# The bias products of a second cross-attention, issued in the fifth step of a recurrent scan instead of after its last key part

## The chip, the cores and the metric

One Trainium2 chip, one NeuronCore of it. The metric is device time of the whole kernel in microseconds (us), the median of several executions. Engines are called PE (TensorE), DVE (VectorE), ACT (ScalarE), POOL (GpSimd) and SP (SyncE, which here only issues DMAs). Each engine works through its own list of instructions in order; semaphores tie the lists together.

## The reference

The input x is 4 sequences of 256 tokens of 256 numbers. It passes four layers: a recurrent block (RWKV: token shift, mixes, projections, a scan over time with an 8x8 state in each of 32 heads, a group norm, an output projection, and a channel mix), an audio-style cross-attention with 16 heads, a second recurrent block, and last a block with two cross-attentions and an MLP. The part that matters here is one cross-attention of the last block, and the scan of the second recurrent block:

```python
def step(s, rkvw):                                  # scan of a recurrent block, over time
    r_t, k_t, v_t, w_t = rkvw
    a = k_t[:, :, :, None] * v_t[:, :, None, :]
    out = jnp.einsum('bhk,bhkd->bhd', r_t, u * a + s)
    return (a + w_t[:, :, :, None] * s, out)
...
kh = (kv_in @ wk + bk).reshape(b, t, H, K)          # H = 16 heads of K = 128
vh = (kv_in @ wv + bv).reshape(b, t, H, K)
kh = jnp.concatenate([kh, jnp.broadcast_to(bias_k, (b, 1, H, K))], axis=1)
vh = jnp.concatenate([vh, jnp.broadcast_to(bias_v, (b, 1, H, K))], axis=1)
weights = jax.nn.softmax(jnp.einsum('bqhk,bthk->bhqt', qh, kh) / scale, axis=-1)
ctx = jnp.einsum('bhqt,bthk->bqhk', weights, vh).reshape(b, q_len, H * K)
return ctx @ wo + bo
```

The value bias bv and the additional value row bias_v of each head reach the output only through wo. The kernel therefore multiplies them by wo ahead of time (16 heads, 128 rows of wo each) and keeps the result, 32 rows of 256 numbers, for the end of each cross-attention.

## The kernel before

Everything between the layers stays on the chip. A recurrent block is `rwkv(li)` on each engine (li is 0 or 1), and its scan is cut into S = 8 steps, one for each row k of the 8x8 states. Per step, DVE makes an outer product (L1487), the scan itself (L1478) and a product with the readout vector (`readout`, L1495); ACT makes the inputs of the next step (`scan_inputs`, L1103 and L1104). The products of the steps are added up in two ways: POOL issues a DMA that adds one product into AS (L1869, six of them, for steps 1 to 5 and a bonus term; AS is the memory of XNT), and at the end PE adds AS and the last two products, MK[0] and MK[1], in banks 4 to 7 (`add_rows_up`, L676).

Into the scan of each recurrent block are woven the keys of the first cross-attention of the last block, 16 heads in 32 key parts, 16 in each scan. A key part is two 128x128x512 matmuls in the program (L610, four PE instructions in the trace), a copy with bias by ACT (`key_out`, L1069) and a store by SP (L450). KEY_STEPS[1] = (2, 2, 2, 2, 2, 3, 3, 0) says how many of them belong to each step of the second scan. `key_part` waits until the part two before it has been copied out, since the parts alternate between two banks; and ACT takes the parts of step k only behind `scan_inputs(k + 1)`, which waits for scan k of DVE. The parts of the second scan are numbered 16 to 31 here; 24 and 25 are those of the fifth step (k = 4).

The bias products are `bias_products(a, bank)` on PE (L599; 16 matmuls in the program, 32 instructions in the trace) and `bias_rows(a, bank)` on ACT (one copy to WAUX, L1074); a is 0 for the first and 1 for the second cross-attention. They wait for the transfers of `load_aux(a)` (L469, L470) and for `part_biases(a)` on POOL (L1855, L1856). Those of a = 1 stand behind the last key part, in bank 7. As `add_rows_up` writes banks 4 to 7, PE waits at L709 for the copy (waux_out of 2) ahead of it.

After `add_rows_up`, ACT and DVE copy the four banks to AS (L1147, L1528), SP turns the layout (`from_scan`, L457), and PE goes on with the group norm (L721, L728) and the output projection.

Of the kernel before, what the change touches and what calls it, by code (L numbers as in the profile page):

```python
# [48 lines left out]
def build_program(nc, x_in, ctx_in, mask_in, prev_in, s0_in, const_in, wrk_in, vec_in, veca_in,  # L49
                  w1l_in, w3_in, wv_in, rows_in, bv_in, biasv_in, fc1_in, fc2_in, out):  # L50
    with ExitStack() as stack:
# [149 lines left out]
        def key_parts(li, k):  # L201
            first = KEYS_A * li + sum(KEY_STEPS[li][:k])
            return range(first, first + KEY_STEPS[li][k])
# [345 lines left out]
        def _(pe):  # L549
# [34 lines left out]
            def audio_keys(q):  # L584
                pe.wait_ge(v1_ready, q + 1)
                proj(4 + q, W1L[:, 1, :, :].rearrange("p c e -> p (c e)"), 0, AT, q % 2, q // 2).then_inc(k1_proj, 1)

            def audio_values(pair):
                if pair == 0:
                    pe.wait_ge(ld_w1l, 16)  # L590
                    pe.wait_ge(at_ready, 4)
                rows(4 + pair, W1L[:, 2, :, :].rearrange("p c e -> p (c e)"), AT, pair).then_inc(v1_proj, 1)

            def bias_products(a, bank):

                pe.wait_ge(ld_wo, 16 * (a + 1))
                pe.wait_ge(bias_parted, 2 * a + 2)
                for h in range(H3):
                    last = nc.tensor.matmul(banks[bank][0:32, 0:E], BVD[:, h, :], WOALL[:, h, :], start=(h == 0),  # L599
                                            stop=(h == H3 - 1))  # L600
                last.then_inc(aux_ready, 1)

            def key_part(n):

                h, hf = n // 2, n % 2
                pe.wait_ge(ld_kw, 16 * (h // 8 + 1))
                if n >= 2:
                    pe.wait_ge(k_staged, n - 1)
                for c in range(C):
                    last = nc.tensor.matmul(banks[1 + n % 2][:, :], KWR[:, h % 8, c, :], CTF[:, c, hf * HALF:(hf + 1) * HALF],  # L610
                                            start=(c == 0), stop=(c == C - 1))
                last.then_inc(k_full, 1)

            def rwkv(li, lns, where):
# [65 lines left out]
                for k in range(S):  # L680
                    if k == 0 and li == 0:
                        pe.wait_ge(at_ready, 4)
                    if k == 1:
                        pe.wait_ge(g_ready, 4 * (li + 1))
                        if li == 0:
                            for pair in range(4):
                                audio_values(pair)
                    if k == 1:
                        pe.wait_ge(coef_rk, li + 1)
                        for kk in range(S):  # L690
                            last = nc.tensor.matmul(banks[0][:, 0:T], IDENT, RK[:, kk, :], start=(kk == 0),
                                                    stop=(kk == S - 1))
                        last.then_inc(coef_sum, 1)
                        if li == 0:
                            for q in range(4):
                                audio_keys(q)
                    if li == 0 and k == 2:
                        pe.wait_ge(k1_out, 4)
                    if li == 1 and k == 0:
                        pe.wait_ge(waux_out, 1)  # L700
                    for n in key_parts(li, k):
                        key_part(n)
                if li == 0:
                    pe.wait_ge(coef_ready, 1)
                if li == 1:
                    bias_products(1, 7)

                if li == 1:
                    pe.wait_ge(waux_out, 2)  # L709
                pe.wait_ge(summed, 16 * SUMS * (li + 1))  # L710
# [97 lines left out]
            def audio():  # L808
# [14 lines left out]
                for it in range(N + 3):  # L823
# [12 lines left out]
                    if it >= 6 and it % 4 == 2:  # L836
                        audio_out((it - 6) // 4)

            rwkv(0, (0, 2), LOW)
            audio()  # L840
            rwkv(1, (3, 4), HIGH)

            def three(out_, lh, ll, rh, rl, first, last):
# [161 lines left out]
        def _(act):  # L1005
# [66 lines left out]
            def bias_rows(a, bank):  # L1072
                act.wait_ge(aux_ready, a + 1)
                nc.scalar.copy(WAUX[a], banks[bank][0:32, 0:E]).then_inc(waux_out, 1)  # L1074

            def rwkv(li, lns, turns, where):
# [39 lines left out]
                def keys_out(k):  # L1116
                    for n in key_parts(li, k):
                        key_out(n)
# [9 lines left out]
                for k in range(S):  # L1128
# [11 lines left out]
                            for q in range(4):  # L1140
                                audio_keys(q)
                    keys_out(k)
                if li == 1:
                    bias_rows(1, 7)
                for q in range(2):
                    act.wait_ge(totalled, li + 1)
                    nc.scalar.copy(AS[:, 2 * q:2 * q + 2, :],  # L1147
# [73 lines left out]
            ln_act(act, 0, (0, 1))  # L1221
            act.wait_ge(ld_small, 80)
            rwkv(0, (0, 2), (0, 3), LOW)
            audio()
            rwkv(1, (3, 4), (5, 6), HIGH)

            def wo_high(H, par):
# [811 lines left out]
```

## Time and profile before

| | us |
|---|---|
| median of 3 runs | 1202.66 |
| lowest and highest run | 1200.24 and 1205.3 |
| the profiled execution, its time | 1201.28 |
| the profiled execution, its span | 1199.5 |
| PE busy | 1083.2 (90% of the span) |
| DVE busy | 860.6 (72%) |
| ACT busy | 682.6 (57%) |
| POOL busy | 346.5 (29%) |

The time is what the device needed for the whole execution; the span reaches from the first to the last instruction in the trace of the same execution, 1.8 us less. The busy shares are means over stages with very different limits. The second scan lies between about 404 and 484 us of the span.

### The profile page before, as it was taken

To read this page: it belongs to the slowest core of one execution; us is meant where nothing else is said; L and a number is where in the kernel's file an instruction comes from. 1 tells how busy PE (TensorE), PEld (TensorE's weight loads), DVE (VectorE), ACT (ScalarE), POOL (GpSimd) and SP (SyncE) were. 2 spreads that over 40 slices of the span, in tenths; PEclk is the share of its full clock that TensorE was granted. 3 is DMA by queue.
4 is the path that set the end of the run, shared out by engine and by line. 5 is a ranking of instruction groups with operands and counts; after the bars stand their busy time and mean duration, and the time that the engine had idled before them with its cause. 6 is when DMAs were issued, how large, how long until landed. Compare 5 with 4: busy or idle time off the path is not lost.

```text
span 1199.5 us, 20780 instructions
## 1 busy us (share of the span) xinstructions
PE 1083.2 (90%) x6640; PEld 838.8 (70%) x6640; DVE 860.6 (72%) x1862; ACT 682.6 (57%) x1634; POOL 346.5 (29%) x450
## 2 busy tenths in 40 slices
PE   6988778898879967788999999999999999999988
PEld 3444246565544432366899999997899999999878
DVE  6469947488853699377787778877677777777762
ACT  4455433476633433145777777775766666666771
POOL 2420000000015110010655555561433444334600
PEclk9999889999989988899999999999999999999999
DMA  6595820200024978111212222110101010020001
GB/s 226 64 130 110 214 44 1 114 2 2 1 80 59 137 199 210 35 56 59 92 60 70 66 70 69 62 31 20 31 19 36 22 35 31 17 70 5 6 1 36
DMA packets 47421, 77.66 MB, mean 65 GB/s; under 512 B 8450, under 2 KB 32516, under 8 KB 45188
## 3 DMA queue, kind: packets, MB, share of 16 engines
q1 hardware_dynamic: 45636, 64.34, 20.8%
q0 software_dynamic: 1728, 12.58, 5.2%
q8 instruction: 33, 0.54, 0.2%
q14 instruction: 24, 0.20, 0.1%
HBM read 44.40 MB, written 9.44 MB: 45 GB/s over the span
## 4 chain that ended last, share of the span: by engine, by line
PE 55%; DVE 3%; ACT 2%; POOL 1%; issue 0%; DMA 0%; SPq 0%; ACTq 0%
PE bank L845 15%; PE bank L847 14%; PE bank L846 14%; PE bank L915 5%; PE bank L564 2%; PE bank L676 1%; PE bank L886 1%; PE bank L553 1%; PE bank L599 1%; PE bank L721 1%; POOL P L1925 0%; PE bank L312 0%; DVE XNT L288 0%; DVE AR L1478 0%; PE bank L728 0%
## 5 line engine op out<-in xcount | busy, mean ns | idle before, releaser
L1925 POOL TENSOR_TENSOR P<-P,RI 128x257 f32<-128x257 f32 x256 | 151.9, 615 | 230.9 <-DVE RI L1713 230.1
L1280 ACT ACTIVATE P<-bank,NM 128x257 f32<-128x257 f32 x256 | 119.5, 473 | 80.6 <-DVE NM L1702 78.5
L1707 DVE TENSOR_TENSOR PT3l<-bank,PT3h 128x512 fp32r<-128x512 f32 x128 | 87.1, 681 | 35.0 <-ACT PT3h L1270 35.0
L610 PE MATMUL bank<-CTF,AR 128*128 128x512 f32 x128 | 71.3, 711 | 37.8 <-ACT AR L1069 28.8
L1702 DVE TENSOR_REDUCE NM<-bank 128x1 f32<-128x257 f32 x256 | 97.4, 418 | 3.7 <-PE bank L847 1.6
L553 PE MATMUL bank<-AR,WRK 128*128 128x512 f32 x208 | 96.8, 621 | 3.0 <-ACT AR L1095 2.8
L1270 ACT CAST PT3h<-bank 128x512 fp32r<-128x512 f32 x128 | 75.9, 593 | 28.7 <-PE bank L915 28.7
L1695 DVE TENSOR_TENSOR X<-bank,X 128x512 f32<-128x512 f32 x128 | 87.1, 681 | 2.4 <-PE bank L886 2.4
L1848 POOL TENSOR_TENSOR AR<-AR 128x512 f32<-128x512 f32 x8 | 8.2, 1038 | 268.1 <-ACT AR L1056 268.1
L610 PEld LDWEIGHTS bank<-CTF,AR 128*128 128x128 f32 x128 | 28.0, 228 | 78.9 <-issue 72.3
L553 PEld LDWEIGHTS bank<-AR,WRK 128*128 128x128 f32 x208 | 41.3, 202 | 55.0 <-issue 52.9
L845 PE MATMUL bank<-PT3h,V3h 128*128 128x256 f32 x256 | 79.8, 312 | 0.0
L915 PE MATMUL bank<-CONST,P 128*128 128x128 f32 x512 | 77.3, 273 | 1.8 <-POOL P L1925 1.6
L845 PE MATMUL bank<-WVh,CTh 128*128 128x256 f32 x256 | 72.7, 284 | 3.3 <-DVE AR L1583 2.4
L1478 DVE TENSOR_TENSOR_SCAN AR<-AR,EPSC 128x2048 f32<-128x2048 f32 x16 | 71.7, 4484 | 3.3 <-ACT AR L1104 1.7
L845 PE MATMUL bank<-K3h,Q3h 128*128 128x258 f32 x256 | 72.5, 283 | 1.0 <-ACT P L1280 1.0
L845 PE MATMUL bank<-WOh,C3h 128*128 128x256 f32 x256 | 73.2, 286 | 0.0
L1689 DVE TENSOR_TENSOR V3l<-bank,V3h 128x512 fp32r<-128x512 f32 x64 | 44.3, 692 | 39.5 <-ACT V3h L1265 39.5
L847 PE MATMUL bank<-WVh,CTl 128*128 128x256 f32 x256 | 72.4, 283 | 0.0
L846 PE MATMUL bank<-WVl,CTh 128*128 128x256 f32 x256 | 72.4, 283 | 0.0
L847 PE MATMUL bank<-K3h,Q3l 128*128 128x258 f32 x256 | 72.4, 283 | 0.0
L846 PE MATMUL bank<-K3l,Q3h 128*128 128x258 f32 x256 | 72.1, 282 | 0.0
(214 smaller groups left out, 3274.7 us busy)
## 6 DMA issues: line engine op xcount, KB each, us to landing
XNT<-AR POOLq DMA_DIRECT2D x12, 1024.0 KB, 7.1
AR<-AR SPq DMA_DIRECT2D x64, 128.0 KB, 6.7
keys<-AR SPq DMA_DIRECT2D x32, 256.0 KB, 3.3
WQK<-in_w SPq DMA_DIRECT2D x32, 256.0 KB, 2.6
KV<-keys SPq DMA_DIRECT2D x16, 512.0 KB, 3.2
KV<-in_w SPq DMA_DIRECT2D x2, 2048.0 KB, 8.0
WV<-in_wv SPq DMA_DIRECT2D x16, 256.0 KB, 2.6
WO<-in_w SPq DMA_DIRECT2D x32, 128.0 KB, 2.0
```

Source lines behind the costliest of these rows:

```text
L553: last = nc.tensor.matmul(banks[bank][:, :], w[:, col + stride * c + P * m:col + stride * c + P * m + P], rhs[:, 4 * c + 2 * hf:4 * c + 2 ...
L610: last = nc.tensor.matmul(banks[1 + n % 2][:, :], KWR[:, h % 8, c, :], CTF[:, c, hf * HALF:(hf + 1) * HALF], start=(c == 0), stop=(c == C ...
L845: nc.tensor.matmul(out_, lh, rh, start=first, stop=False)
L846: nc.tensor.matmul(out_, lh, rl, start=False, stop=False)
L847: return nc.tensor.matmul(out_, ll, rh, start=False, stop=last)
L915: last = nc.tensor.transpose(banks[2][:, ss * T + tt * P:ss * T + (tt + 1) * P], P3[:, s % 2, tt, ss * P:(ss + 1) * P], IDENT)
L1270: nc.scalar.copy(PT3h[:, s % 2, :, :], banks[2][:, :].rearrange("p (s t) -> p s t", s=2)).then_inc(pt3_hi, 1)
L1280: nc.scalar.activation(P3[:, s % 2, tt, 0:T + 1], banks[tt][:, 0:T + 1], ACT.Exp, bias=NM3[:, s % 2, tt:tt + 1], accum_out=RS3[:, s % 2, t ...
L1695: nc.vector.tensor_tensor(X[:, v, :], banks[bank][:, :].rearrange("p (m d) -> p m d", m=2), X[:, v, :], ALU.add).then_inc(o_added, 1)
L1702: nc.vector.tensor_reduce(NM3[:, s % 2, tt:tt + 1], banks[tt][:, 0:T + 1], AX_X, ALU.max, negate=True).then_inc(s3_max, 1)
L1707: nc.vector.tensor_tensor(PT3l[:, s % 2, :, :], banks[2][:, :].rearrange("p (s t) -> p s t", s=2), PT3h[:, s % 2, :, :].bitcast(F32), ALU. ...
L1925: nc.gpsimd.tensor_tensor(P3[:, s % 2, tt, 0:T + 1], P3[:, s % 2, tt, 0:T + 1], RI3[:, s % 2, tt:tt + 1].to_broadcast([P, T + 1]), ALU.mul ...
```

## The change

PE issues `bias_products(1, ...)` inside the loop over the steps, ahead of the key parts of the step k = 4 of the second scan, and writes bank 3 instead of bank 7. ACT makes its copy behind the key copies of the same step, from bank 3. The wait of PE at L709 stays where it is, ahead of `add_rows_up`. Nothing else changes: the number of instructions, their operands' sizes and the transfers are the same.

```diff
@@ PE
                     if li == 1 and k == 0:
                         pe.wait_ge(waux_out, 1)
+                    if li == 1 and k == 4:
+                        bias_products(1, 3)
                     for n in key_parts(li, k):
                         key_part(n)
                 if li == 0:
                     pe.wait_ge(coef_ready, 1)
-                if li == 1:
-                    bias_products(1, 7)
-
                 if li == 1:
                     pe.wait_ge(waux_out, 2)
                 pe.wait_ge(summed, 16 * SUMS * (li + 1))
@@ ACT
                     keys_out(k)
-                if li == 1:
-                    bias_rows(1, 7)
+                    if li == 1 and k == 4:
+                        bias_rows(1, 3)
```

## Rows read from the trace of the kernel before

**Rows 1.** The chain that ended last, 467 to 509 us: start, us, what.
```profile
475.16 1.95 PE bank L610 x4
477.12 7.04 PE bank L599 x32
484.18 0.37 ACT W1L L1074
484.59 10.58 PE bank L676 x24
495.20 1.30 DVE XNT L1528 x2
...
498.55 3.27 DMA AR<-XNT
...
501.95 6.75 PE bank L721 x8
508.70 3.43 PE bank L728 x8
```

**Rows 2.** Timeline of PE, 400 to 500 us: start, us, instructions, idle before.
```profile
436.58 5.31 PE L610 MATMUL bank<-CTF,AR 128*128 128x512 f32 x8 [5.18 <-ACT AR L1069]
447.88 6.48 PE L610 MATMUL bank<-CTF,AR 128*128 128x512 f32 x8 [5.98 <-ACT AR L1069]
...
477.05 7.09 PE L599 MATMUL bank<-KV,W1L 128*32 128x256 f32 x32
484.59 3.70 PE L676 MATMUL bank<-XNT,CONST 128*128 128x512 f32 x8 [0.45 <-ACT W1L L1074]
488.13 7.03 PE L676 MATMUL bank<-AR,CONST 128*128 128x512 f32 x16
```

**Rows 3.** Timeline of DVE, 400 to 510 us.
```profile
474.64 2.28 DVE L1495 TENSOR_TENSOR AR<-AR 128x2048 f32<-128x2048 f32 x1
477.02 4.48 DVE L1478 TENSOR_TENSOR_SCAN AR<-AR,EPSC 128x2048 f32<-128x2048 f32 x1
481.54 2.29 DVE L1495 TENSOR_TENSOR AR<-AR 128x2048 f32<-128x2048 f32 x1
495.20 1.29 DVE L1528 COPY XNT<-bank 128x512 f32<-128x512 f32 x2 [11.37 <-PE bank L676]
```

**Rows 4.** Timeline of POOL, 400 to 510 us.
```profile
427.08 2.30 POOL L1856 TENSOR_SCALAR W1L<-BVC 128x16 f32<-128x16 f32 x1
...
468.84 0.86 POOL L1869 DMA_DIRECT2D XNT<-AR  x1 [6.64 <-DMA XNT<-AR]
```

**Rows 5.** DMA issues, 468 to 478.4 and 400 to 520 us: KB, median us to landing.
```profile
XNT<-AR POOLq DMA_DIRECT2D x1, 1024.0 KB, 8.8
...
XNT<-AR POOLq DMA_DIRECT2D x6, 1024.0 KB, 7.1
```

**Rows 6.** DMA issues, 416 to 420 us.
```profile
KV<-in_w SPq DMA_DIRECT2D x1, 2048.0 KB, 8.0
W1L<-in_biasv SPq DMA_DIRECT2D x1, 256.0 KB, 9.0
```

**Rows 7.** Timeline of ACT, 400 to 510 us.
```profile
447.05 1.26 ACT L1069 ACTIVATE AR<-bank,VECA 128x512 f32<-128x512 f32 x2
454.25 0.20 ACT L1103 COPY AR<-S 128x8 f32<-128x8 f32 x1 [5.94 <-DVE AR L1478]
454.35 1.89 ACT L1104 COPY AR<-AR 128x2040 f32<-128x2040 f32 x1
456.15 1.26 ACT L1069 ACTIVATE AR<-bank,VECA 128x512 f32<-128x512 f32 x2
463.35 0.21 ACT L1103 COPY AR<-S 128x8 f32<-128x8 f32 x1 [5.94 <-DVE AR L1478]
```

**Rows 8.** Timelines of PE and of DVE, 118 to 180 us: end of the first scan.
```profile
145.61 3.04 PE L610 MATMUL bank<-CTF,AR 128*128 128x512 f32 x4 [3.71 <-ACT AR L1069]
148.44 4.26 PE L676 MATMUL bank<-XNT,CONST 128*128 128x512 f32 x8
...
151.99 2.29 DVE L1495 TENSOR_TENSOR AR<-AR 128x2048 f32<-128x2048 f32 x1
159.60 1.29 DVE L1528 COPY XNT<-bank 128x512 f32<-128x512 f32 x2 [5.32 <-PE bank L676]
```

**Rows 9.** Stretches of the span: busy us of PE, PEld, DVE, ACT, POOL; PEclk, DMA share, GB/s.
```profile
474.00:477.00 3.00, 1.84 (x4) 0.68 (x4) 2.93 (x2) 1.60 (x3) 0.00 (x0) 1.00 0.90 190
...
484.20:495.20 11.00, 10.57 (x24) 4.48 (x24) 0.00 (x0) 0.34 (x2) 0.00 (x0) 1.00 0.00 0
...
501.90:508.00 6.10, 6.05 (x7) 2.48 (x8) 1.50 (x2) 1.75 (x3) 0.00 (x0) 0.50 0.31 62
```

**Rows 10.** Timeline of PE, 118 to 180 us: the same group norm in the first block.
```profile
166.25 5.65 PE L721 MATMUL bank<-AR,CONST 128*128 128x512 f32 x8 [6.69 <-DMA AR<-XNT]
```

**Rows 11.** Waits, 495 to 600 us, those for a DMA: us in total, times, longest.
```profile
PE bank L721 <- DMA AR<-XNT: 6.8, 1, 6.8
...
ACT WQKh L1009 <- DMA WQK<-in_w: 0.4, 1, 0.4
```

## The prediction

> **What bounds the kernel now.** I read the page's shares first and put them aside: PE is busy for 90% of the span, but the moved work lies in a stage that the busy share does not describe. The chain that ended last tells what counts there. At the end of the second scan it runs through the last key part (to 477.1 us), then the bias products (7.04 us), ACT's copy of them (0.37 us), and only then the row sums of L676 (10.58 us, to 495.17), whose end releases the copies of AS [rows 1]. So the bias products stand in line with everything behind them, though their result is not used before the end of the last cross-attention. What holds the sums back is the wait at L709 on their copy: PE's idle before L676 is 0.45 us, ended by the copy [rows 2].
>
> Next I looked at what else the sums need, in the timelines of DVE and POOL and in the DMA issues. AS needs the last adding transfer; MK[0] needs the readout of step 6, which ends at 474.64 + 2.28 = 476.92; MK[1] needs the readout of step 7, which ends at 481.54 + 2.29 = 483.83 [rows 3]. The last adding transfer is issued at 468.84 and lands 8.8 us later, at 477.64 [rows 4, 5]. DVE has nothing else to do until the sums are through: it idles 11.37 us [rows 3]. So there is room of several us, and not all of it is free, since the readout of step 7 ends only 0.76 us before the sums begin.
>
> **The removal.** Without the bias products, PE comes to the sums at 475.16 + 1.95 = 477.11. The wait at L709 is met by then (below). The last adding transfer lands at 477.64; the start of L721 at 501.95 behind a transfer that landed at 498.55 + 3.27 = 501.82 shows 0.13 us from landing to start [rows 1]. So the sums start at 477.77. AS and MK[0] are two thirds of 10.58 us, 7.05 us, which brings them to 484.82; by then MK[1] has been there for 1.0 us. The last third, 3.53 us, ends at 488.35 in place of 495.17. **Gain: 6.82 us.** It is less than the 7.04 + 0.37 + small gaps that are taken out, because the last adding transfer is late next, by 0.66 us.
>
> Bounds of this term. From above: if the adding transfer lands before 477.11, the sums start there and end at 487.69, a gain of 7.5 us; the readout of step 7 forbids more, as the last third can't start before 483.83 (that end would be 487.4). From below: the first scan has the same ending with no bias products in it. There DVE idles 5.32 us before the same copy [rows 8], against 11.37 us here [rows 3]; the difference is 6.05 us. It is smaller because the first 8 of the sums took 4.26 us and the last key part 3.04 us there [rows 8], against 3.70 and 1.95 us here [rows 1, 2]: a slower clock, for which see the rivals. I take 6.8, the value from this scan's own rows, since most runs of both kernels should share whatever the clock does.
>
> **The addition.** PE now makes the 32 bias instructions between key parts 23 and 24. Part 23 ends at 436.58 + 5.31 = 441.89, and PE then idles for 5.98 us until ACT has copied part 22, at about 447.7 [rows 2, 7]. The inputs are there: wo lands at about 416.5 + 8 = 424.5 and the value biases at about 417 + 9 = 426 [rows 6], and POOL has parted the biases by 427.08 + 2.30 = 429.4 [rows 4], 12.5 us ahead. So the bias products run from 441.89 to about 441.89 + 7.1 = 449.0: 6 us of them fill the idle time and 1.1 us pushes parts 24 and 25. These need 2 x 1.95 = 3.9 us at the full clock and end at 452.9; before, they ended at 447.88 + 6.48 = 454.36, because after the idle time they ran slowly. ACT reads part 24 at 456.15, behind its inputs for the next scan step [rows 7], so 3.3 us of cover are left. Cost on the path: nothing. If the whole of the bias products and both parts ran at half the clock (14.2 + 6.5 us), part 25 would end at 462.6, and ACT's copy of part 25 would still be done by about 463.3; its next scan inputs are due at 463.35 [rows 7], so only the bias copy of 0.37 us would be left to delay them.
>
> Queued behind the moved work on PE are parts 24 to 31; part 26 waits for the copy of part 24 (456.8), as before. On ACT the moved copy (0.37 us) comes at 457.41, and ACT has nothing to do from there to 463.35 [rows 7]. SP's stores follow ACT's copies, which don't move. No DMA is moved; SP's later load of an output bias row waits for the copy too, but behind waits that come far later. Bank 3 was last used by the bias products of the first cross-attention, copied out before step 0, and is not needed again before L709; its cost is nothing. The extra waits of the moved block on PE and ACT are met when reached.
>
> **Behind the sums.** The gain must survive to the end. The copies, the turn of the layout and L721 all follow from the sums [rows 1]. From 495 to 600 us the only waits for a transfer are the 6.8 us for that turn and 0.4 us for a weight [rows 11], and the weight loads there are issued on counts that come out of this same chain. Nothing in this stretch has its time from elsewhere, so the 6.8 us should pass through whole. One thing may vary: L721 took 6.75 us here and 5.65 us in the first block [rows 1, 10], so about 1.1 us either way hangs on where the clock rises.
>
> **Sum.** The profiled execution took 1201.28 us (span 1199.5). 1201.28 - 6.8 = 1194.5 us. The median of the runs shown is 1.4 us above that execution: 1202.66 - 6.8 = 1195.9 us. I forecast 1195.8 us.
>
> **Rivals.**
> *The clock takes part of it.* The sums run at a granted clock of 1.00 now, right behind the bias products [rows 9, 2]. After the change only the last key part precedes them, after 2 us of idle time. Where PE had idled 6.8 us, the clock was 0.50 (1.2 GHz) and 8 instructions of the same shape took 6.75 us instead of 3.43 [rows 1, 9]. If that fell on the sums of the new kernel alone, the end would be 3.3 us later: gain 3.5 us, 1199.2 us. For it speaks the end of the first scan, where it cost 0.6 us on the sums and 1.1 us on the key part [rows 8]; against it, that a fall of the clock before 477 would also have slowed the bias products of the kernel before, so that it cancels, and that the clock stayed at 1.00 through the 2 us pause at 474 here [rows 9].
> The Trainium skill ("TensorE: Matmul & The Clock Gate", Part 1) says that the slow clock is the default and that it is sustained activity that releases it. Rows 9 agree on both levels. By that rule alone the sums, robbed of the dense work ahead of them, would start slowly and the time would be this rival's.
>
> *The adding transfer becomes the bound.* It takes over at 477.11 already. For it speaks that it landed in 8.8 us, where the six of its kind have a median of 7.1 us [rows 5]; so its landing is not steady. Each us that it lands later costs one us. In this execution it can't have been later than 481.54, since the readout of step 7 waits for it too (L1494) and started there without idling [rows 3]. With a start at 481.6 the sums end at 492.2: gain 3.0 us, 1199.7 us.
>
> *Slower: the bias products hold up the scan.* PE is in order, so were their inputs late, parts 24 and 25 would wait with them, then ACT, then its inputs for scan step 6, then DVE, which is the bound up to 483.8. ACT must have parts 24 and 25 and its copy behind it by 463.35; from 452.9 there is slack of about 463.35 - 1.26 - 0.37 - 452.9 = 8.8 us. To lose more than the 6.8 us gained, the inputs must come 15.6 us later than 441.9, at 457.5. They were ready at 429.4. At 460, for example, the time would be some 2.5 us over before: 1205 us.
>
> *Nothing changes.* It would need a wait behind the sums with a time of its own; [rows 11] has none. 1202.7 us.
>
> **How the numbers follow.** The forecast (gain of 6.0 to 7.5 us) 0.73, the clock 0.12, the transfer 0.07, nothing 0.06, slower 0.02. About 0.5%, 6.0 us, is what a measurement of this kernel can tell from no change; the forecast lies only just over it, so of its 0.73 some 0.67 comes out as faster, of the clock's and the transfer's 0.02; the rest is within 0.5%. Faster 0.69, same 0.28, slower 0.03. Range: gains of 3.0 to 7.5 us from the median before give 1195.2 to 1199.7; its own runs spread by 2.5 us to either side, a median of several by about half that, which puts the lower end at 1193.0 and lets the upper end stand at 1199.6, as gains under 4 us have less than 1 chance in 10. The likeliest case alone: 1193.5 to 1197.8.
>
> **What the changed profile would show.** The 32 instructions of L599 stand at about 442 us, behind a key part, with no idle time before the key part that follows them; ACT's second copy of L1074 stands at about 457 us; DVE's scans start at the same times as before (the last at 477.0). L676 starts within 1 us of the last key part's end, released by the DMA into XNT and not by ACT; its 24 instructions take some 10.6 us; DVE idles 4.5 to 5.3 us before L1528 instead of 11.4. From there on all is about 6.8 us earlier. Wrong would be: sums of L676 with PEclk of 0.5 over most of 477 to 484 us, an idle time of some us before them, a scan that starts later, or a distance from L1528 to the end that has grown.

## The result and the profile after

| | before | after |
|---|---|---|
| median (6 runs each) | 1203.11 us | 1193.83 us |
| lowest and highest | 1200.1 and 1205.3 | 1191.91 and 1198.22 |
| the profiled execution, its time | 1201.28 | 1192.56 |
| its span | 1199.5 | 1190.7 |

The ratio of after to before is 0.993, with a 95% interval of 0.9906 to 0.9954: a gain of 5.5 to 11.3 us on 1203. The forecast was a gain of 6.8 us and 1195.8 us. The medians lie 9.3 us apart, more than the 7.5 us that the prediction gave as the most the change could be worth, so the time falls inside the stated range only through the width allowed there for the scatter of runs.

The page's shares hardly changed (PE busy 1083.0 us, DVE 860.8). The chain that ended last did. Of the changed kernel, 465 to 503 us, start, us, what:

```profile
472.57 2.83 PE bank L610 x4
475.39 11.14 PE bank L676 x24
486.53 0.02 issue
486.56 1.30 DVE XNT L1527 x2
...
497.33 2.00 PE bank L720 x4
499.34 3.43 PE bank L727 x8
```

Set beside [rows 1]: L599 and L1074 are gone from the chain, and the row sums follow the last key part directly. (Lines behind the edit are numbered one lower: L1074 is L1073, L1478 is L1477, L1495 is L1494, L1528 is L1527.) The work itself is to be found some 35 us earlier, in the timeline of PE, 434 to 510 us:

```profile
433.99 6.34 PE L610 MATMUL bank<-CTF,AR 128*128 128x512 f32 x8 [5.18 <-ACT AR L1068]
440.26 7.09 PE L599 MATMUL bank<-KV,W1L 128*32 128x256 f32 x32
447.29 3.70 PE L610 MATMUL bank<-CTF,AR 128*128 128x512 f32 x8
454.38 6.39 PE L610 MATMUL bank<-CTF,AR 128*128 128x512 f32 x8 [3.39 <-ACT AR L1068]
...
475.19 4.47 PE L676 MATMUL bank<-XNT,CONST 128*128 128x512 f32 x8
479.49 7.03 PE L676 MATMUL bank<-AR,CONST 128*128 128x512 f32 x16
```

Where an idle time of 5.98 us stood behind part 23 [rows 2], there are now the 32 bias instructions, with no idle time in front of parts 24 and 25. DVE's timeline shows what that cost the scan:

```profile
403.40 4.48 DVE L1477 TENSOR_TENSOR_SCAN AR<-AR,EPSC 128x2048 f32<-128x2048 f32 x1
...
478.94 2.29 DVE L1494 TENSOR_TENSOR AR<-AR 128x2048 f32<-128x2048 f32 x1
486.56 1.29 DVE L1527 COPY XNT<-bank 128x512 f32<-128x512 f32 x2 [5.32 <-PE bank L676]
```

The last readout ends 481.23 - 403.40 = 77.83 us after the start of the first scan step. Of the kernel before, the first scan step in the timeline of DVE, 400 to 510 us:

```profile
406.00 4.48 DVE L1478 TENSOR_TENSOR_SCAN AR<-AR,EPSC 128x2048 f32<-128x2048 f32 x1
```

So before, it was 483.83 - 406.00 = 77.83 us as well: nothing. The idle time of DVE ahead of the copies fell from 11.37 [rows 3] to 5.32 us. This gives a yardstick that leaves out the wandering of the rest of the kernel: the stage from the start of the first scan step of the second scan to the end of the row sums. It was 89.16 us and is 83.12 (486.52 - 403.40), **6.04 us less**. Of the 8.8 us between the two spans, 2.6 lie ahead of the scan (it starts at 403.40 instead of 406.00), where nothing was changed, and 0.2 net behind the sums.

### The profile page after: what moved, and what is told of

Read it like the earlier page. It is cut to its first block, busy times and chain, and to the rows that moved or that the text cites. A ratio compares the mean times of both kernels' runs of the same rounds, so it can differ in the third digit from the quotient of the medians.

```text
span 1190.7 us, 20780 instructions
## 1 busy us (share of the span) xinstructions
PE 1083.0 (91%) x6640; PEld 838.6 (70%) x6640; DVE 860.8 (72%) x1862; ACT 681.5 (57%) x1634; POOL 346.1 (29%) x450
## 4 chain that ended last, share of the span: by engine, by line
PE 53%; DVE 3%; ACT 2%; POOL 1%; issue 0%; SPq 0%; DMA 0%; ACTq 0%
PE bank L844 15%; PE bank L846 14%; PE bank L845 14%; PE bank L914 5%; PE bank L564 2%; PE bank L676 1%; PE bank L885 1%; DVE XNT L288 1%; PE bank L312 0%; SPq L457 0%; POOL P L1924 0%; DVE AR L1477 0%; DMA AR<-XNT 0%; ACT HF L1340 0%; PE bank L727 0%
## 5 line engine op out<-in xcount | busy, mean ns | idle before, releaser
L1477 DVE TENSOR_TENSOR_SCAN AR<-AR,EPSC 128x2048 f32<-128x2048 f32 x16 | 71.7, 4484 | 4.7 <-ACT AR L1103 3.1
```

## The experiments

All are judged by that stage in one profile each, and by medians of 6 to 12 runs beside runs of the kernel before on the same chip (their medians: 1203.14 us beside the second changed kernel, the one at the end, left out and three times; 1202.86 beside before again, four times, keys earlier and split; 1203.43 beside the seventh step, MK[0] first and the third changed kernel). S is the start of the first scan step (taken as 0 in each row), R the end of the last readout, E the end of the row sums, each read in the timelines as above; us.

| kernel | R - S | E - R | stage | median | ratio to before (95%) |
|---|---|---|---|---|---|
| before | 77.83 | 11.33 | 89.16 | 1203.11 | |
| before, again | 77.83 | 11.33 | 89.16 | 1204.67 | 1.0008 (0.9986 to 1.0031) |
| after | 77.83 | 5.29 | 83.12 | 1193.83 | 0.9930 (0.9906 to 0.9954) |
| after, again | 77.83 | 4.54 | 82.37 | 1194.55 | 0.9927 (0.9901 to 0.9954) |
| after, third | 77.81 | 5.29 | 83.10 | 1194.05 | 0.9928 (0.9900 to 0.9956) |
| at the end, bank 3 | 77.82 | 12.46 | 90.28 | 1201.56 | 0.9990 (0.9972 to 1.0008) |
| in the seventh step | 77.81 | 9.63 | 87.44 | 1200.57 | 0.9987 (0.9972 to 1.0001) |
| left out | 77.83 | 3.75 | 81.58 | 1196.05 | 0.9937 (0.9913 to 0.9962) |
| three times | 79.06 | 3.76 | 82.82 | 1196.87 | 0.9948 (0.9926 to 0.9969) |
| four times | 85.96 | 3.75 | 89.71 | 1204.96 | 1.0021 (0.9996 to 1.0046) |
| keys earlier | 77.83 | 6.42 | 84.25 | 1194.60 | 0.9919 (0.9890 to 0.9948) |
| MK[0] first | 77.83 | 5.29 | 83.12 | 1196.57 | 0.9950 (0.9932 to 0.9969) |
| split, order, keys | 77.83 | 3.79 | 81.62 | 1197.55 | 0.9944 (0.9922 to 0.9966) |

### The kernels before and after, again

No edit. Expected of the first repeat of the changed kernel:

> The changed kernel once more, for the size of the gain. In the two profiles at hand the stretch from the end of the last readout to the end of the row sums shrank from 11.33 to 5.29 us (6.0 us), while 2.6 us more of the difference arose before the second scan began, where nothing was changed. Theory: the change is worth 6 to 7 us and the rest is spread between executions, so the gain over before is 6 to 7.5 us and the profile shows this stretch at 4.5 to 5.5 us, with or without a difference ahead of the scan. Rival: the earlier end of the kernel has a second cause beside the sums, and the gain is 8.5 us or more here too.

The stage was 82.37 us, 6.8 us under before. The median was 1194.55 us, 8.6 us under before (1203.14): outside the 6 to 7.5 us expected and just over the rival's bound of 8.5. This profile differs from the first at the sums (timeline of PE, 428 to 495 us):

```profile
477.57 1.96 PE L610 MATMUL bank<-CTF,AR 128*128 128x512 f32 x4 [2.01 <-ACT AR L1068]
480.23 3.67 PE L676 MATMUL bank<-XNT,CONST 128*128 128x512 f32 x8 [0.71 <-DMA XNT<-AR]
483.74 7.03 PE L676 MATMUL bank<-AR,CONST 128*128 128x512 f32 x16
```

Here the key part and the sums ran at the full clock and the sums waited 0.71 us for the last adding transfer, which took 8.8 us to land. The DMA issues of the last adding transfer, first of the first changed profile (462 to 476 us), then of this one (467 to 482 us):

```profile
XNT<-AR POOLq DMA_DIRECT2D x1, 1024.0 KB, 7.2
```

```profile
XNT<-AR POOLq DMA_DIRECT2D x1, 1024.0 KB, 8.8
```

The repeat is the forecast's case to some hundredths of a us: E - S = 82.37, against 488.35 - 406.00 = 82.35.

> The kernel before against itself. It shows what the comparison makes of no change, and gives a second profile: the stretch from the start of the first scan step of the second scan to the end of the row sums was 89.2 us in the first. Theory: a ratio within 0.3% of 1 and 88.5 to 90 us for that stretch; the start of that scan, 406.0 us in the first profile and between 403.4 and 411.6 us in the five others, wanders by some us of itself. Rival: the stretch itself wanders by several us, and then the gain read in it is partly chance.

A ratio of 1.0008 and the same 89.16 us to the hundredth, while the start of the scan lay at 405.37 us instead of 406.00. The stage did not wander between these two executions. That can't be said of the changed kernel, whose three profiles have 83.12, 82.37 and 83.10 us.

> The changed kernel a third time, for the size. The stage from the scan's start to the end of the sums was 89.16 us in both profiles of the kernel before and 83.12 and 82.37 in those of the changed one, 6.0 and 6.8 us less; the medians over whole runs were 9.3 and 8.6 us apart. Theory: the stage is all there is to it, the rest of the difference is the scatter of whole runs; here the stage is 82.3 to 83.2 us and the median difference 5 to 9 us, on average over the three nearer to 7. Rival: a further gain of 2 us lies outside the stage; then the difference is 8 us or more a third time.

The stage was 83.10 us as expected, the median 9.4 us under before (1203.43). So the theory fell in its second half: three times 8.6 us or more. See what stays open, below.

### The work or the wait?

```diff
                 if li == 1:
-                    bias_products(1, 7)
-
-                if li == 1:
-                    pe.wait_ge(waux_out, 2)
+                    bias_products(1, 3)
                 pe.wait_ge(summed, 16 * SUMS * (li + 1))
...
                 add_rows_up(MK[1], False, True).then_inc(totalled, 1)
+                if li == 1:
+                    pe.wait_ge(waux_out, 2)
...
-                    bias_rows(1, 7)
+                    bias_rows(1, 3)
```

> The bias products stay behind the last key part, but in bank 3, and PE waits for their copy only after the row sums. This takes the wait away and leaves the work in line. Theory: the 7.0 us of PE work are what counted, the wait only its 0.45 us; the row sums begin 7.1 us after the last key part and the time is 0 to 1 us under before. Rival: the wait for the copy (and bank 7) was what held the sums; then most of the gain of the changed kernel, 5 us or more, shows here as well.

A ratio of 0.9990, not to be told from no change. The stage was 90.28 us, 1.1 us over before, where 0 to 1 us under was expected. The chain, 470 to 500 us:

```profile
474.04 2.66 PE bank L610 x4
476.70 7.96 PE bank L599 x32
484.66 10.51 PE bank L676 x24
```

The wait between L599 and L676 is gone, and yet the sums begin no sooner: 79.7 us after the start of the scan instead of 78.6. The granted clock was 0.50 from 476 to 478 us in this execution, and the key part took 2.66 us instead of 1.95, the bias products 7.96 instead of 7.04. Without these 1.6 us the stage would be about 0.5 us under before, an estimate, and that is what the wait was worth. It is the place of the work that counts, not the wait or the bank.

### What does the work cost in the fifth step?

```diff
-                for h in range(H3):
-                    last = nc.tensor.matmul(banks[bank][0:32, 0:E], BVD[:, h, :], WOALL[:, h, :], start=(h == 0),
-                                            stop=(h == H3 - 1))
+                heads = 1 if a else H3
+                for h in range(heads):
+                    last = nc.tensor.matmul(banks[bank][0:32, 0:E], BVD[:, h, :], WOALL[:, h, :], start=(h == 0),
+                                            stop=(h == heads - 1))
```

> The changed kernel with only one of the 16 heads in the bias products of the second cross-attention (2 instructions instead of 32; the other heads' value biases are missing from the output). Theory: in the fifth step they cost nothing, so this kernel takes as long as the changed one, within 1 us. Rival: the moved work still costs something where it stands now (it delays key parts, or takes transfers' time), and leaving it out saves 1 to 3 us more.

R - S is 77.83 us with the 32 instructions and with 2: in the scan they cost nothing. The median is 2.2 us above that of the first changed kernel, outside the 1 us expected, and on the side that the rival doesn't explain either. Its E - R of 3.75 us is the shortest possible, MK[1] alone behind the last readout. Here the clock was up and the sums began at once (479.91, behind a key part from 478.12 of 1.95 us), as the transfer had landed (7.5 us after its issue at 471.83). That makes its stage 0.8 to 1.5 us shorter than those of the changed kernel, all of it behind the last readout.

```diff
-                for h in range(H3):
+                for h in [*range(H3)] * (3 if a else 1):
```

> The changed kernel with the bias products of the second cross-attention made three times over in the fifth step (same result, 96 instructions instead of 32). Theory: from the end of key part 23 the block and the parts 24 and 25 take 21.3 + 3.9 us, which puts ACT's copies about 5 us past the time at which it must make the inputs of the scan step 6, so the scan is held up by 4 to 6 us and the time is 4 to 6 us above the changed kernel, still under before. Rival: the cover ends earlier than I worked out, and the full 14 us show.

The scan was held up by 1.23 us, not by 4 to 6. The block did take its time, and ACT was as late as worked out. The timelines of ACT and, below it, of DVE, 458 to 478 us:

```profile
471.78 0.69 ACT L1068 ACTIVATE AR<-bank,VECA 128x512 f32<-128x512 f32 x1 [1.03 <-PE bank L610]
472.37 0.34 ACT L1073 COPY W1L<-bank 32x256 f32<-32x256 f32 x1
472.62 0.20 ACT L1102 COPY AR<-S 128x8 f32<-128x8 f32 x1
472.72 1.89 ACT L1103 COPY AR<-AR 128x2040 f32<-128x2040 f32 x1
```

```profile
468.94 2.29 DVE L1486 TENSOR_TENSOR AR<-AR 128x2040 f32<-128x2040 f32 x1
471.14 2.29 DVE L1494 TENSOR_TENSOR AR<-AR 128x2048 f32<-128x2048 f32 x1
474.73 4.48 DVE L1477 TENSOR_TENSOR_SCAN AR<-AR,EPSC 128x2048 f32<-128x2048 f32 x1 [1.31 <-ACT AR L1103]
```

ACT makes its inputs at 472.62 instead of 468.94, right after the scan before: 3.7 us late. But DVE has an outer product and a readout to make between its scans, 4.5 us, while the inputs take 2.1 us. So 2.4 us of the delay are covered there and 1.31 us show as idle time. ACT's inputs may come some 2.5 us later than the prediction had it before the scan is held up. The stage as a whole was 82.82 us, no longer than the changed kernel's, since the last key part and the sums ran without a loss to the clock this time (1.95 and 3.60 us for the first 8) and E - R was 3.76 us. The median was 3.0 us above the first changed kernel's, under the 4 to 6 expected.

> The changed kernel with the bias products made four times over in the fifth step (128 instructions). With three times the last readout ended 79.06 us after the scan's start instead of 77.83: only 1.2 us late, as DVE has 2.7 us of work of its own between ACT's inputs and its next scan. Theory: that cover is used up at three times, so the fourth block shows whole; the last readout ends 85 to 87 us after the scan's start, and the time is 6 to 8 us above the three-times kernel, 0 to 3 us above the kernel before. Rival: there is more cover on the way that I don't see, and the fourth block adds 4 us or less.

With a fourth block (`* (4 if a else 1)`) R - S grew by another 6.90 us, which is the block whole (128 instructions took 27.81 us in the timeline of PE, 96 took 20.91). The stage came to 89.71 us, 0.55 us over before. The median was 8.1 us above that of three times and 2.1 us above before, but at a ratio of 1.0021 (0.9996 to 1.0046) the time can't be told from before. In the stage, that is the rival "slower", found where the cover is used up.

### The same move, two steps later

```diff
-                    if li == 1 and k == 4:
+                    if li == 1 and k == 6:
                         bias_products(1, 3)
...
-                    if li == 1 and k == 4:
+                    if li == 1 and k == 6:
                         bias_rows(1, 3)
```

> The bias products in bank 3 ahead of the key parts of the seventh step (k = 6) instead of the fifth. Theory: what the move is worth depends on idle time of PE behind it. In the seventh step only some 2 us of it are left ahead of the last key part, so the block pushes parts 29 to 31 and ACT's copies, and PE waits for ACT's copy of the bias rows behind that of part 31: the sums end 9 to 10 us after the last readout (11.33 in the kernel before, 4.5 to 5.3 in the changed one), 1 to 2.5 us under the kernel before. Rival: it is enough that the block isn't behind the last key part; then this is as fast as the changed kernel, within 1 us.

The theory held: E - R = 9.63 us, a stage 1.7 us under before. Timeline of PE, 440 to 500 us:

```profile
468.74 7.09 PE L599 MATMUL bank<-KV,W1L 128*32 128x256 f32 x32
475.76 5.42 PE L610 MATMUL bank<-CTF,AR 128*128 128x512 f32 x12
482.20 3.70 PE L676 MATMUL bank<-XNT,CONST 128*128 128x512 f32 x8 [1.02 <-ACT W1L L1073]
```

The block fills what idle time there is and pushes the three key parts behind it.

### The clock and the order at the sums

```diff
-KEY_STEPS = ((2, 0, 2, 3, 3, 3, 3, 0), (2, 2, 2, 2, 2, 3, 3, 0))
+KEY_STEPS = ((2, 0, 2, 3, 3, 3, 3, 0), (2, 2, 2, 2, 3, 3, 2, 0))
```

> The changed kernel with the key parts of the last steps shared out as 3, 3, 2 instead of 2, 3, 3, so that the last key part ends some 4.5 us before the last adding transfer lands. Theory: PE then idles about 5 us ahead of the row sums, the clock falls to 0.50 for their first part, and the end of the sums comes 5.5 to 8 us after the last readout (5.3 and 4.5 us in the two profiles of the changed kernel), the time 1 to 3 us above the changed kernel. Rival: the sums are bound by their data alone; they start with the landing and end 3.8 to 4.6 us after the last readout, the time within 1 us of the changed kernel or under it.

The stage did what the clock theory says, E - R = 6.42 us. Timeline of PE, and two stretches with their granted clock (the column before the DMA share):

```profile
476.13 6.63 PE L676 MATMUL bank<-XNT,CONST 128*128 128x512 f32 x8 [3.81 <-DMA XNT<-AR]
482.60 7.03 PE L676 MATMUL bank<-AR,CONST 128*128 128x512 f32 x16
```

```profile
476.00:482.00 6.00, 5.87 (x7) 2.50 (x8) 5.87 (x3) 0.00 (x0) 0.00 (x0) 0.50 0.19 74
482.00:489.60 7.60, 7.60 (x18) 3.04 (x16) 1.21 (x1) 0.00 (x0) 0.00 (x0) 0.99 0.00 0
```

The sums had all their data and still took 6.63 us for the first 8 instructions, as they ran at 1.2 GHz. The median did not follow: 1194.60 us, as the changed kernel's, where 1 to 3 us more were expected. A difference of 1 to 2 us in the stage is below what whole runs show.

```diff
-                pe.wait_ge(summed, 16 * SUMS * (li + 1))
-                add_rows_up(AS, True, False)
                 pe.wait_ge(read_out, 8 * li + S - 1)
-                add_rows_up(MK[0], False, False)
+                add_rows_up(MK[0], True, False)
+                pe.wait_ge(summed, 16 * SUMS * (li + 1))
+                add_rows_up(AS, False, False)
```

> The changed kernel with MK[0] added up ahead of AS. Theory: where PE came to the sums before the last adding transfer had landed (0.7 us in one of the two profiles), MK[0] fills that wait, so PE has no idle time there and the sums end 3.8 to 4.5 us after the last readout with the clock up, up to 5.3 us with it down. Rival: MK[0] isn't ready in time either, and the idle time stays.

No idle time before the sums (MK[0] starts 477.43), but the granted clock was down again, 0.50 from 477 to 479 us: 4.64 us for the first 8 instructions, E - R = 5.29 us. Inconclusive on its own purpose, since in this execution, as in the first and third of the changed kernel, the transfer wasn't late (7.2 us from issue to landing in all three).

The last kernel has both edits above, and splits the bias products so that half of them keeps PE at work ahead of the sums. `bias_products` takes the heads that it works on as a third argument there, and signals ACT after the last head only; this part of the edit is not shown:

```diff
                     if li == 1 and k == 4:
-                        bias_products(1, 3)
+                        bias_products(1, 3, range(0, 8))
                     for n in key_parts(li, k):
                         key_part(n)
+                    if li == 1 and k == 6:
+                        bias_products(1, 3, range(8, H3))
...
-                    if li == 1 and k == 4:
+                    if li == 1 and k == 6:
                         bias_rows(1, 3)
```

> The changed kernel with three further edits: key parts shared out as 3, 3, 2, the bias products split (8 heads in the fifth step, 8 behind the last key part in the seventh, which keeps PE at work there), and MK[0] added up ahead of AS. Theory: PE works until about 1 us before the sums, the clock stays up, AS no longer waits for the transfer, and the sums end 3.7 to 3.9 us after the last readout, where only MK[1] is left: 0.7 to 1.5 us under the changed kernel in the stage, which the time hardly shows. Rival: the second half of the bias products ends late or the clock falls all the same, and the stage is as long as in the changed kernel or longer.

```profile
469.60 3.64 PE L599 MATMUL bank<-KV,W1L 128*32 128x256 f32 x16
475.29 3.67 PE L677 MATMUL bank<-AR,CONST 128*128 128x512 f32 x8 [2.05 <-DVE AR L1497]
478.80 3.60 PE L677 MATMUL bank<-XNT,CONST 128*128 128x512 f32 x8
482.23 3.60 PE L677 MATMUL bank<-AR,CONST 128*128 128x512 f32 x8
```

The stage is the shortest of all that do the whole work: 81.62 us, E - R = 3.79 us, all three sums at the full clock (granted 1.00 from 475.3 to 485.9 us). PE waited 2.05 us for the readout that MK[0] needs, where about 1 us was expected. The time does not show it: 0.9944 against 0.9930, intervals overlapping. There is no ground to prefer it.

## Why the prediction was right

**What bounds.** Right. The bias products stood in line ahead of the sums; the wait on their copy did not matter by itself (bank 3 at the end: 0.9990).

**The removal, 6.82 us.** Right in kind. In the stage it measured 6.04, 6.79 and 6.06 us. The second of these is the forecast's case, with the transfer that lands 8.8 us after its issue and 0.7 us of waiting. In the other two the transfer was in time (7.2 us), the sums followed the key part at once instead of being released by the transfer, and the clock took its share instead: in the first, the key part took 2.83 us instead of 1.95 and the sums 11.14 instead of 10.58, at a clock of 0.50 from 474 to 476 us (below). The lower bound, 6.05 us, taken from the end of the first scan, is what two of three executions gave: the first scan was the better model of what follows once the bias products are gone. The assumption that both kernels share what the clock does was the weak step, and it is the part of this term that was mis-sized. The kernel before had 7.04 us of steady work ahead of its sums and showed E - R = 11.33 us both times, and the end-placed bank 3 kernel lost 1 us to the clock in the same place, so the cost can fall on a kernel of either order, but it isn't equal in each execution. What decides on it in a given execution is not shown.

```profile
473.00:474.00 1.00, 1.00 (x3) 0.51 (x2) 1.00 (x1) 0.00 (x1) 0.00 (x0) 0.76 1.04 395
474.00:475.00 1.00, 1.00 (x2) 0.34 (x1) 0.91 (x2) 0.00 (x0) 0.00 (x0) 0.50 0.72 283
475.00:476.00 1.00, 1.00 (x2) 0.34 (x1) 1.00 (x1) 0.57 (x1) 0.00 (x0) 0.50 0.00 0
476.00:477.00 1.00, 1.00 (x3) 0.44 (x2) 1.00 (x1) 0.12 (x1) 0.00 (x0) 0.54 0.03 12
477.00:478.00 1.00, 1.00 (x4) 0.49 (x3) 1.00 (x1) 0.00 (x0) 0.00 (x0) 1.00 0.65 250
```

These are stretches of one us of the first changed profile; the clock is the third number from the end.

**The addition, nothing.** Right: R - S stayed at 77.83 us, and leaving the work out changed it by nothing. The cover was mis-sized. The prediction put ACT's deadline for its scan inputs at the time at which they were made before (463.35). DVE needs them only after its outer product and readout, 2.4 us later than ACT can finish them. So for "slower" ACT had to be about 2.5 us later than stated; three blocks cost the scan 1.23 us, four cost it 8.1 us.

**Behind the sums.** In the profiles the rest did not take the gain back: from the end of the sums to the end of the kernel 704.3 us before, 704.2 after. L721 was faster in the first changed profile (sums' end to the end of L728 16.25 us, against 16.98) and as slow as before in the second (16.95), inside the 1.1 us allowed.

**The rivals.** The clock took 1.4 us in the first changed profile (0.88 on the key part, 0.56 on the sums), and the rival had 3.3. Against the forecast that is a loss of 0.8 us only, since the forecast had counted 0.66 us of waiting for the transfer, which did not occur. With the keys earlier it took 2.9 us of the sums alone (13.5 us from their start to their end instead of 10.58). The transfer bound the sums by 0.7 us in one of three profiles. The Trainium skill's rule ("TensorE: Matmul & The Clock Gate", Part 1), that steady work releases the clock, agrees with the keys-earlier kernel (0.50 behind 3.8 us of idle time) and with the split kernel (1.00 on all sums); weighed alone it would have overstated the loss for this change.

**What stays open.** The medians of the three comparisons are 9.3, 8.6 and 9.4 us under before, the stage 6.0 to 6.8. The excess of about 2 us is inside each interval (from 5.3 us), yet it came three times. The profiled executions don't contain it: from the start of the second scan to the end of the execution (its time less the start of that scan) they took 795.3 and 793.8 us before, and 789.2, 788.5 and 788.8 after, 5.8 us less in the mean. That leaves the stretch ahead of the scan, and the executions that weren't profiled. From the end of L728 to the end of the kernel, before took 687.4 and 686.8 us, after 687.9, 687.4 and 688.0. Kernels with the same stage also differ by 2 to 3 us in their medians (MK[0] first 1196.57 us with 83.12; after 1193.83 to 1194.55), so medians of whole runs here carry about that much that isn't the stage's. What whole runs do show is that the slower ones had the lower mean granted clock: of 26 executions of the kernel before, the fastest took 1194.62 us at 0.969 and the slowest 1209.54 us at 0.956. The changed kernel's runs had 0.965 in the mean, those of the kernel before beside them 0.962 and 0.963. Part of that difference gains no time: parts 24 and 25 now run at 1.00 and ran at 0.57 before (447.9 to 454.4 us), where DVE sets the pace. Whether the rest is the excess, and why the clock would be higher, was not found.

## What to carry to other kernels

Look in the chain for work whose result is needed late but which stands in an engine's list ahead of something that all others wait for, and move it to where that engine idles for about as long as the work takes and what it pushes has room (here 6 us of idle time for 7 us of work); the same move into a gap of 2 us instead of 6 gave 1.7 us instead of 6 to 7. When working out how far a block may push its neighbours, follow the delay to the engine that bounds, since its own work between two waits is cover too. And where whole runs scatter by some us, compare a stage between two instructions of the bounding engine: it repeated to the hundredth of a us in two executions of the kernel before, and to 0.75 us in three of the changed one, where whole runs of one kernel lay up to 15 us apart.

## What the runs showed of the hardware

The end of the last sums is set by three things, of which the first two differ between executions of one program: when an adding transfer of 1 MB lands (7.2 and 8.8 us after its issue in two profiles of the changed kernel), where the clock falls and rises (first 8 sums in 3.67 or 4.47 us; 6.63 us behind 3.8 us of idle time), and DVE's last readout, which stayed in place in all kernels but those with three and four blocks. The start of the second scan wandered between 403.4 and 411.6 us over all thirteen profiles, more than the whole effect of the change, while the scan from there to its last readout took 77.81 to 77.83 us in every kernel that didn't push it.
